# Splitting the tokenizer's weights in place, with a new order of steps and a fusing lag of four

**Trace summary.** How to read it: one execution, slowest core, us unless ns; L and a number is a source line. 1 busy time by engine, 2 the same in 40 slices (tenths; PEclk the granted TensorE clock), 3 DMA queues, 4 the chain that set the end, 5 groups by cost and what they waited for, 6 DMA issues and landing times.

```text
span 365.4 us, 7572 instructions; the slowest of 8 cores (359.8 to 365.4 us)
## 1 busy us (share of the span) xinstructions
PE 338.9 (93%) x2769; PEld 245.6 (67%) x2769; DVE 270.6 (74%) x560; ACT 260.6 (71%) x442; POOL 186.1 (51%) x223
## 2 busy tenths in 40 slices
PE   0899999997999899998999999999999998999985
PEld 0886897785787687665566766667666765665673
DVE  1789988959477676699986878868795889474543
ACT  3978758836457787787789888897889888760531
POOL 4000100008459577789985676856675666651000
PEclk9988989889699899999999999999999999999999
DMA  6958988978000012121221122212222121222001
GB/s 168 326 187 218 332 235 275 323 264 283 3 3 0 3 22 39 30 43 24 44 45 35 35 43 46 43 23 47 46 43 45 35 44 34 45 43 45 0 2 54
DMA packets 41012, 32.61 MB, mean 89 GB/s; under 512 B 34128, under 2 KB 35344, under 8 KB 40720
## 3 DMA queue, kind: packets, MB, share of 16 engines
q1 hardware_dynamic: 40976, 32.14, 33.0%
HBM read 23.77 MB, written 0.49 MB: 66 GB/s over the span
## 4 chain that ended last, share of the span: by engine, by line
PE 78%; DVE 8%; issue 5%; ACT 4%; DMA 3%; POOL 1%; POOLq 0%; DVEq 0%; SPq 0%; ACTq 0%
PE banks L852 28%; PE banks L253 15%; PE banks L523 4%; PE banks L265 4%; PE banks L815 3%; PE banks L424 2%; ACT sources L937 2%; DMA sources<-sources 2%; PE banks L803 2%; PE banks L804 2%; PE banks L802 2%; PE banks L801 2%; PE banks L805 2%; PE banks L832 2%; PE banks L833 2%
## 5 line engine op out<-in xcount | busy, mean ns | idle before, releaser
L852 PE MATMUL banks<-large,sources 128*128 128x384 bf16 x720 | 128.8, 331 | 1.9 <-DMA sources<-sources 1.6
L937 ACT ACTIVATE sources<-banks,fixed 64x384 f32<-64x384 f32 x160 | 106.6, 666 | 23.7 <-PE banks L815 21.6
L852 PEld LDWEIGHTS banks<-large,sources 128*128 128x128 bf16 x720 | 66.5, 96 | 50.6 <-DMA sources<-sources 2.2
L1111 POOL TENSOR_TENSOR sources<-sources 128x384 bf16<-128x384 f32 x80 | 70.8, 891 | 43.1 <-ACT sources L937 42.7
L253 PE MATMUL banks<-large 128*128 128x384 bf16 (+1 forms) x288 | 58.1, 368 | 10.4 <-ACT large L183 10.4
L253 PEld LDWEIGHTS banks<-large 128*128 128x128 bf16 (+1 forms) x288 | 44.0, 167 | 20.9 <-issue 10.4
L1104 POOL TENSOR_TENSOR heads<-heads,fixed 128x6 f32<-128x6 f32 x40 | 54.5, 1363 | 3.1
L994 DVE TENSOR_REDUCE heads<-heads 128x6 f32<-128x384 f32 x40 | 22.0, 550 | 25.0 <-ACT heads L924 25.0
L321 POOL TENSOR_TENSOR fixed<-fixed 128x2 f32<-128x2 f32 (+1 forms) x3 | 1.3, 422 | 75.4 <-DVE fixed L336 75.4
L666 POOL TENSOR_TENSOR large<-large 128x768 bf16<-128x768 f32 (+1 forms) x21 | 34.2, 1647 | 0.0
L832 PE MATMUL banks<-fixed,sources 128*128 128x65 bf16 x240 | 26.4, 193 | 3.6 <-POOL sources L1111 3.5
(11 more groups left out here) (173 smaller groups left out, 652.3 us busy)
## 6 DMA issues: line engine op xcount, KB each, us to landing
large<-in_wf SPq DMA_DIRECT2D x24, 384.0 KB, 9.1
large<-in_tok_w SPq DMA_DIRECT2D x9, 576.0 KB, 8.3
sources<-in_wq_t SPq DMA_DIRECT2D x1, 3072.0 KB, 21.4
large<-in_x SPq DMA_DIRECT2D x6, 384.0 KB, 9.1
kv_weights<-in_kv_w SPq DMA_DIRECT2D x1, 1536.0 KB, 13.4
sources<-sources SPq DMA_TRANSPOSE x40, 2.8
large<-in_wo SPq DMA_DIRECT2D x1, 576.0 KB, 9.2
fixed<-in_bf SPq DMA_DIRECT2D x1, 384.0 KB, 18.4
```

Of the source, the lines that this page charges most:

```text
L852: last = self.nc.tensor.matmul(self.ps_y[:, half, 0:self.HC], lhs, rhs[:, c, half * self.HC:(half + 1) * self.HC], start=c == 0 and n == 0 ...
L937: last = self.nc.scalar.activation(self.phi[sign * DH:(sign + 1) * DH, k % 2, :, head, :], self.turned_at(k)[rows, 0:self.PAIRS * P].rearr ...
L1111: self.nc.gpsimd.tensor_tensor(self.phi_lo[:, k % 2, :, head], self.phi[:, k % 2, :, head], self.phi_hi[:, k % 2, :, head], ALU.subtract). ...
```

**Old kernel.**

| what | value |
|---|---|
| median of 3 runs | 365.99 us (365.68 to 366.11) |
| profiled execution | 367.07 us; span of its slowest core 365.4 us (others from 359.8) |
| busy: TensorE, VectorE, ScalarE, GpSimd | 338.9, 270.6, 260.6, 186.1 us |
| chain that ended last | TensorE 78%, VectorE 8%, issue 5%, ScalarE 4%, DMA 3% |
| TensorE from 9 to 30, 30 to 60, 60 to 92, 92 to 130 us | busy 19.58, 30.00, 28.70, 36.46 us; granted clock 0.91, 0.87, 0.90, 0.87 |
| TensorE from 160 to 200, 300 to 330 us | busy 37.09, 27.56 us; granted clock 1.00 |
| GpSimd's first low parts of Wf (L666), eight in a row | from 84.40 us, 11.47 us long |
| TensorE's wait for VectorE (L345) ahead of the turn at 91.70 us | 2.42 us |

**Computes.**

```python
xb = 2.0 * jnp.pi * xyz[..., None] * freq_bands          # 6 bands
feat = jnp.concatenate([jnp.sin(xb), jnp.cos(xb)], axis=-1)
h = jnp.einsum('bnf,of->bno', feat.reshape(b, n, -1), W)  # 6912 -> 192
h = jnp.concatenate([h, txt], axis=1)                    # 640 rows of 192
# attention on _layernorm(h): 12 heads of 64, G = 4 sets of queries
q = einsum(x, Wq) ; q = einsum(q, Wt) + bt ; q = _ln(gelu(q), gt, betat)
out = phi(q) @ (phi(k)^T v) / (phi(q) @ sum(phi(k)) + eps)
fused = gelu(_ln(out @ Wf + bf, gf, betaf)) ; h = h + fused @ Wo + bo
# soft experts: dispatch and combine over 8 x 4 slots
h = h + experts(_layernorm(h))
```

**Change tried.** The tokenizer's weights keep a buffer each and are split in place: the upper 16 bits of each f32 word are the high part, and VectorE writes the low part over the lower 16. Of the pieces only the first and two with one middle group of weights are whole. The products with low features get two banks of their own, which the sum into h adds as a third term. The sign trick on VectorE gives way to an Abs on ScalarE. Key and value weights are split by halves, the second halves during the steps. All low parts of Wf are made by GpSimd, which begins with them after the last row is normalised. The fusing product lags four slots, with three buffers of turned outputs. The squares get a padding column that holds the epsilon. Several calls move within the steps. The core of the diff:

```diff
...
-    WHOLE = (0, 4, 8)
-    SPLIT = tuple(j for j in range(PAIRS * CUTS) if j not in (0, 4, 8))
-    SPLIT_AT = (0, 1, 4, 6, 9, 11)
-
-    def __init__(self, nc, a, arena, acc, h, sem):
-        self.nc, self.a, self.h, self.acc = nc, a, h, acc
+    FEATS, LOWS, WEIGHTS = 3, 2, PAIRS * CUTS
+
+    WHOLE = (0, 8, 11)
+    FIRST_LOW, LAST_SPLIT = (0, 2), (14, 17)
+    SPLIT_AT = (0, 1, 2, 4, 5, 7, 8, 10)
+    SPLIT_ORDER = (1, 2, 0, 3, 4, 6, 7, 8)
...
+        self.w = arena.take(self.WEIGHTS, n, DIM)
+        self.w_both = self.w.bitcast(BF16)
+        self.w_lo, self.w_hi = (self.w_both[:, :, :, part::2] for part in range(2))
+        self.acc_both = acc[:, :, 0:2 * DIM]
+        self.acc_lo, self.acc_hi = (acc[:, :, part:2 * DIM:2] for part in range(2))
...
+        self.nc.scalar.activation(feat[:, g:2 * g], feat[:, 0:g], ACT.Abs).then_inc(self.cos_ready, 1)
+        act.wait_ge(self.cos_ready, n + 1)
         self.nc.scalar.activation(feat[:, 0:g], feat[:, 0:g], ACT.Sin, scale=TWO_PI).then_inc(self.sines, 1)
         self.nc.scalar.activation(feat[:, g:2 * g], feat[:, g:2 * g], ACT.Sin, bias=self.quarter[:, 0:1],
-                                  scale=TWO_PI).then_inc(self.cosines, 1)
-
-    def high_weights(self, act, n):
-        act.wait_ge(self.w_in[n % self.WEIGHTS], 16 * (n // self.WEIGHTS + 1))
-        self.nc.scalar.activation(self.w_b[:, n, :, 0:DIM], self.w_f[:, n % self.WEIGHTS], ACT.Copy).then_inc(self.w_hi_ready, 1)
...
+            dve.wait_ge(self.lows, self.lows_before(n - self.FEATS + 1))
         nc.vector.scalar_tensor_tensor(
             out=feat[:, 0:g].rearrange("p c n -> p (c n)"),
             in0=self.xt[:, self.STEPS.index((u, c))].rearrange("p c n -> p (c n)"), scalar=self.fr[:, 2 * i:2 * i + 1],
             in1=self.near[:, n % 2].rearrange("p c n -> p (c n)"),
-            op0=ALU.mult, op1=ALU.subtract).then_inc(self.cos_ready, 1)
-        dve.wait_ge(self.cos_ready, n + 1)
-        bits = feat.bitcast(I32)
-        nc.vector.tensor_scalar(bits[:, g:2 * g], bits[:, 0:g], SIGN_BIT, None, ALU.bitwise_or).then_inc(self.reduced, 1)
+            op0=ALU.mult, op1=ALU.subtract).then_inc(self.reduced, 1)
 
     def low_weights(self, dve, n):
-        dve.wait_ge(self.w_hi_ready, n + 1)
-        self.nc.vector.tensor_tensor(self.w_b[:, n, :, DIM:2 * DIM], self.w_f[:, n % self.WEIGHTS],
-                                     self.w_b[:, n, :, 0:DIM], ALU.subtract).then_inc(self.w_lo_ready, 1)
+        j = self.SPLIT_ORDER[n]
+        dve.wait_ge(self.w_in[j], 16)
+        if j == 0:
+            dve.wait_ge(self.hi_used, 1)
+        self.nc.vector.tensor_tensor(self.w_lo[:, j], self.w[:, j], self.w_hi[:, j], ALU.subtract).then_inc(self.w_lo_ready, 1)
...
-        self.nc.vector.tensor_tensor(rows, self.acc[:, 2 * u:2 * u + 2, DIM:2 * DIM], rows, ALU.add).then_inc(self.h_done, 1)
+        self.nc.vector.tensor_tensor(rows, self.acc_lo[:, 2 * u:2 * u + 2], rows, ALU.add).then_inc(self.h_second, 1)
+        dve.wait_ge(self.h_second, u + 1)
+        low = self.low_acc[:, u, 0:2 * DIM].rearrange("p (t n) -> p t n", n=DIM)
+        self.nc.vector.tensor_tensor(rows, low, rows, ALU.add).then_inc(self.h_done, 1)
...
-                last = self.nc.tensor.matmul(self.acc[:, 2 * u + t, 0:DIM], self.low[:, m % self.LOWS, k, t * P:(t + 1) * P],
-                                             self.w_b[:, j, k, 0:DIM], start=False,
-                                             stop=n == self.ends(u) - 1 and k == self.SLOTS - 1, skip_group_check=True)
+                last = self.nc.tensor.matmul(self.low_acc[:, u, t * DIM:(t + 1) * DIM],
+                                             self.low[:, m % self.LOWS, k, t * P:(t + 1) * P], self.w_hi[:, j, k],
+                                             start=m == self.FIRST_LOW[u] and t == 0 and k == 0,
+                                             stop=n == self.LAST_SPLIT[u] and k == self.SLOTS - 1, skip_group_check=True)
...
+            pe.wait_ge(self.rows.tokenizer.h_done, kv + 1)
+        if s == TILES:
+            pe.wait_ge(self.w_lo_done, 8)
...
-    LOTS = ((0,), (1, 15, 16, 17), (2, 18), (3, 12, 19, 20), (6, 7, 8, 9, 10, 11), (4, 5), (13, 14, 21, 22, 23), (24,))
-
-    LATE = 17
+    LOTS = ((0, 1), (6, 7, 8, 9), (2, 3), (10, 11, 12, 13, 14), (4, 5), (15, 16, 17, 18, 19), (20, 21, 22, 23), (24,))
+
+    BY_VECTOR = ()
...
-    QRING, SQRING = 4, 3
+    QRING, SQRING, OTRING = 4, 3, 3
...
-    ATTEND_LAG, TURN_LAG, FUSE_LAG = 1, 2, 3
-    MOVE_Y, NORM_Y, TURN_Y, PROJECT, ADD = NO + 3, NO + 4, NO + 5, NO + 7, NO + 8
+    ATTEND_LAG, TURN_LAG, FUSE_LAG = 1, 2, 4
+    MOVE_Y, NORM_Y, TURN_Y, PROJECT, ADD = NO + 4, NO + 5, NO + 6, NO + 8, NO + 9
...
-        if k >= 2:
-            sp.wait_ge(self.s["fused"], k - 1)
-        sp.dma_start_transpose(self.ot[:, k % 2], self.os[:, k % 2]).then_inc(self.o_turned[k % 2], 16)
+        if k >= self.OTRING:
+            sp.wait_ge(self.s["fused"], k - self.OTRING + 1)
+        sp.dma_start_transpose(self.ot[:, k % self.OTRING], self.os[:, k % 2]).then_inc(self.o_turned[k % self.OTRING], 16)
...
-        self.nc.gpsimd.tensor_tensor(var, var, self.rows.eps[:, 0:self.SIX], ALU.add).then_inc(self.s["q_var"], 1)
-        pool.wait_ge(self.s["q_var"], k + 1)
...
-        FOLDS = (2, 2, 2, 1, 1, 0, 2, 2, 0, 0)
-
-        LOWS = (3, 3, 2, 2, 2, 1, 1, 1, 1, 1, 1, 2, 2, 2, 2)
+        FOLDS = (3, 1, 2, 1, 1, 1, 1, 2, 0, 0)
+
+        AHEAD = (TILES + 1, TILES + 2, TILES + 3)
+
+        LOWS = (2, 3, 3, 3, 2, 1, 1, 1, 1, 1, 1, 1, 1, 1, 1, 1, 1, 1)
...
                 tok.multiply_low(pe, PIECES - 1)
-                rows.turn(pe, 1)
-                rows.turn(pe, 2)
                 for s in range(kv.STEPS):
                     kv.project(pe, s, 0)
-                    for d in duos(s)[:1]:
+                    for d in duos(s)[:ahead(s)]:
                         wq.fold(pe, d)
                     kv.project(pe, s, 1)
-                    for d in duos(s)[1:]:
+                    if s == 0:
+                        rows.turn(pe, 1)
+                        rows.turn(pe, 2)
+                    for d in duos(s)[ahead(s):]:
...
-                rows.high_parts(act, 1)
                 tok.store_h(act, 1)
-                rows.high_parts(act, 2)
                 for s in range(kv.STEPS):
-                    kv.key_features(act, s)
-                    for d in duos(s)[:1]:
+                    if s not in AHEAD:
+                        kv.key_features(act, s)
+                    if s == TILES:
+                        kv.store_high(act, 0)
+                    for d in duos(s)[:ahead(s)]:
                         wq.high_parts(act, d)
-                    for d in duos(s)[1:]:
+                    if s == 0:
+                        rows.high_parts(act, 1)
+                        rows.high_parts(act, 2)
...
+                rows.stats(dve, 1)
+                tok.add_h(dve, 1)
                 rows.normalize(dve, 1)
                 rows.normalize(dve, 2)
-                rows.low_parts(dve, 1)
-                tok.add_h(dve, 1)
                 rows.stats(dve, 2)
-                rows.low_parts(dve, 2)
                 kv.ones(dve)
+                att.pad_squares(dve)
                 wq.split_bias(dve)
                 for s in range(kv.STEPS):
-                    for d in duos(s)[:1]:
+                    for d in duos(s)[:ahead(s)]:
                         wq.low_parts(dve, d)
                     kv.values(dve, s)
-                    for d in duos(s)[1:]:
+                    if s == 1:
+                        kv.low_weights(dve, 4)
+                        kv.low_weights(dve, 5)
+                    if s in (2, 3):
+                        kv.low_weights(dve, 4 + s)
+                    if s == TILES:
+                        kv.store_low(dve, 0)
+                    if s == 0:
+                        rows.low_parts(dve, 1)
+                        rows.low_parts(dve, 2)
...
+                pool.wait_ge(rows.norm, TILES)
                 for s in range(kv.STEPS):
-                    if s == 4:
-                        constants.root_slots(pool)
...
```

More of the change, by code:

```diff
@@ L25 @@
 HALF = 256
-SIGN_BIT = -2 ** 31
 TWO_PI = 6.283185307179586
@@ L97, with __init__ @@
     PIECES = tuple((u, i, c) for (u, c), i in itertools.product(STEPS, range(PAIRS)))
-    FEATS, LOWS, WEIGHTS = 3, 2, 3
-    WHOLE = (0, 4, 8)
-    SPLIT = tuple(j for j in range(PAIRS * CUTS) if j not in (0, 4, 8))
-    SPLIT_AT = (0, 1, 4, 6, 9, 11)
-    def __init__(self, nc, a, arena, acc, h, sem):
-        self.nc, self.a, self.h, self.acc = nc, a, h, acc
+    FEATS, LOWS, WEIGHTS = 3, 2, PAIRS * CUTS
[3 more added lines that the diff above has]
+    SPLIT_ORDER = (1, 2, 0, 3, 4, 6, 7, 8)
+    def __init__(self, nc, a, arena, acc, low_acc, h, sem):
+        self.nc, self.a, self.h, self.acc, self.low_acc = nc, a, h, acc, low_acc
         n, g = self.SLOTS, self.GROUPS
         self.xt = arena.take(2 * self.CUTS, g, HALF)
```

(124 more changed lines are left out.)

26 lines of the change are left out of this document (11 added, 15 removed).

**Effect.** Change in run time: -4.2%.

The changed kernel takes 351.12 us (median of 6 runs; the lowest 349.42), the kernel before 366.05 us beside it: a ratio of 0.958 (95% interval 0.9558 to 0.9602), 14.9 us less. Some executions of either kernel are disturbed by a lower clock on a whole die (one of these six, at 393.92 us; without it the median is 351.07); ratios and later medians leave them out.

A forecast was written before the change was run, and what follows sets the result against it. The prediction took TensorE to bound the kernel. Its terms, -2.7 (tokenizer), -4 (GpSimd held back), -3.5 (lag) and -1.5 (VectorE), summed to -11.7 us, from 366 to 354.5 us, range 350 to 360.5.

The forecast's parts named there:

- GpSimd held back: Behind the tokenizer: holding GpSimd until all rows are normalised returns 2 us of waiting and 3 of slow clock; net -4.
- The longer sum into h: Behind the tokenizer: summing three parts into h, with the value projection waiting for it, takes back about 1 us.
- The tokenizer: Tokenizer, bound by TensorE: three of six whole pieces become split, saving about 2.5 to 3 us (-2.7 in the sum).
- ScalarE just below TensorE: Tokenizer: ScalarE gains an absolute value per piece, loses six weight copies, and stays just below TensorE; no separate size.
- the other limit that the forecast feared: Some twelve slots: GpSimd's full queue becomes the limit, 0.4 us each; part of the 368 us case; slower: 0.07.
- Lag four: Fusing steps: one more buffer and a lag of four let transposes land earlier; 2.5 us, perhaps 1 more around 306.
- VectorE relieved near 170 us: Near 170 us: low parts leave VectorE's chain for GpSimd, where TensorE idled 2.9 us in all; gain 1.5 us.

The follow-up runs named there:

- three edits of the old kernel: The old kernel with weights cut off instead of rounded (366.48 us), with GpSimd's wait alone (358.92, 358.67 us), with the lag of four alone (364.63, 365.03 us).
- one of the three: The old kernel with the high part of split weights cut off instead of rounded: 366.48 us, ratio 1.0024.

**Why the prediction was right, and where it was not.**

The time, 351.12 us, lies in the forecast range (350 to 360.5 us, likeliest 354.5). The gain of 14.9 us came from three stages: 6.5 us in the tokenizer (about 2 of them because the old kernel was profiled in an execution with a low clock there), 4.6 in the key stage, 4.0 in the fusing stage (medians of the cores). The largest single cause is one line, GpSimd's wait for the last normalised row: alone in the old kernel it brought the time from 366.08 to 358.8 us (medians of three and of two executions), and without it the new kernel takes 360.03 us instead of 351.12. That is more than the medians of the key stage show, as the slowest core sets the time: in the old kernel's profiled execution it took 63.1 us for the stage, against a median of 59.8.

- **GpSimd held back (forecast: 2 us of TensorE's wait and 3 us of half clock, less 1 for the longer sum into h).** Right in mechanism. GpSimd's low parts of Wf and VectorE's normalising do not run side by side: four instructions that take 1.10 us with GpSimd idle took 4.72 us in the old kernel, and 5.42 us in the new one without the wait. TensorE stood 2.4 us for them, and on five of eight cores then ran at 0.50, its lower level of 1.2 GHz: twelve accumulations in 2.45 us instead of 1.29. With the wait the key stage fell from 59.8 us to 55.5 in the old kernel and 55.2 in the new one, so the new order of steps adds almost nothing to it. The Trainium skill, in "SBUF — State Buffer", section "Who interferes with whom", says that a `tensor_scalar` of VectorE can enter a mode that needs the ports it shares with GpSimd, and that whoever issues second then stands still for a whole instruction; the trace agrees, with 1.36 us per normalising instruction beside 1.43 us for a low part.
- **The longer sum into h (forecast: about 1 us back).** Too large: TensorE's wait for it is 1.07 us, and it was 0.88 before.
- **The tokenizer (forecast: 2.5 to 3 us, from three whole pieces that become split).** This step failed. It took TensorE for the one limit there. Putting all six whole pieces back costs the stage 1.2 us and left the time at 351.02. What was overlooked is that at full clock the old tokenizer waits for sines: 3.2 to 5.0 us on each core in three edits of the old kernel that leave this part's division of work as it was, against 0.4 us in the new kernel with the six whole pieces put back, where TensorE has the same products to do. The stage takes 66.4 to 66.7 us in those three, 63.2 us there, and 62.0 us in the changed kernel; so some 3 us came from the waits. In one of the three VectorE was busy 28.18 of 30 us, and ScalarE stood 12.6 us ahead of its sines for the sign bit that VectorE set (0.56 us on each of 18 pieces); with an Abs on ScalarE in its place it stands 1.6 us. The six weight copies (1.15 us each) that leave ScalarE make room for that Abs: with Abs on ScalarE and the copies left in place the old kernel took 369.7 us. Leaving out the copies alone was not tried, and buffers and order changed too, so how the 3 us divide stays open.
- **The tokenizer's clock.** The forecast read the busy stretch as a TensorE limit and did not ask why the granted clock was 0.87 there. It was 0.81 in three stretches of 15 us, and that made TensorE look like the limit. This is on record for the one profiled execution: on the chips of the experiments the old kernel ran without it and took 363.5 to 368.3 us all the same, with TensorE waiting for sines instead. It accounts for about 2 us of the stage (68.5 against 66.4), and the change gains as much without it: 13.5 us with the six whole pieces put back (364.57 to 351.02). The Trainium skill, in "TensorE: Matmul & The Clock Gate", section "Seeing it yourself", tells of a limiter that takes a whole die to 13/16 of its clock under dense products and holds it there while the load lasts. The value and the four cores alike agree with it; but here the low clock ended three times with TensorE still busy, and no core showed it in the nine other profiled executions.
- **ScalarE just below TensorE (forecast).** Right: 28.64 of 30 us beside TensorE's 28.88. GpSimd's fuller queue, the other limit that the forecast feared, did not bind either: TensorE's waits for its low query features were 1.9 to 4.8 us a core from 120 to 322 us in the old kernel and are 1.0 us in the new one. Which part of the change did this was not tried.
- **Lag four (forecast: 3.5 us, as transposes land before their fusing step).** Right that these waits go, wrong in size. The row of 2.78 us that the forecast priced is the transposing DMA itself; TensorE ran a fusing step beside it and idled 0.11 us. In all, TensorE waited 1.4 to 2.9 us a core for transposes in the old kernel (1.6 on the slowest). Alone in the old kernel the lag gave 364.63 and 365.03 us, not to be told from 363.9 to 367.3: the transposes' waits went, and those for low query features grew to 4.6 us on the slowest core. In the new kernel the loss of the fourth slot costs 6.3 us: 4.3 us of waiting for a low part of Wf that GpSimd makes late, 1.9 us for transposes, and half clock behind them. So its larger part, which the forecast did not name, is that it lets GpSimd start 4.4 us later and take all the low parts.
- **VectorE relieved near 170 us (forecast: 1.5 us).** From 160 to 200 us TensorE is busy 1.9 us longer on the slowest core, which fits; but the wait for VectorE there, 1.5 us, stood on that core alone, and it was not tried alone. The fusing stage gained 4.0 us, where lag and relief together had been forecast at 5.

So the sum came out 3.2 us short. The key stage was right in mechanism and near in size by its median (4.6 us against 4), though the wait is worth more than that on the slowest core; the tokenizer's term was read off the wrong engine and too small; the fusing stage came near its forecast partly by luck, since the lag's term was priced from a row that was no wait.

**What to carry to other kernels.**

Ask of every GpSimd operation which VectorE instructions it meets in time: holding back work that has slack, by one wait, was worth more here than all the splitting of weights. A DMA in the chain that ended last is not yet a wait of TensorE: look at what TensorE does meanwhile (here it idled 0.11 of 2.78 us). A stretch in which TensorE shows busy at a low granted clock does not prove that TensorE is the limit; look at the next engine's busy share, and at an execution at full clock. Two parts of a change can be worth more together than apart (here the wait is worth 7.3 us alone and 8.9 in the new kernel, the lag nothing clear alone and 6.3 in the new kernel), so undo each in the new kernel and make each alone in the old one.

**What the hardware showed that was not expected.**

- A granted clock of 0.81 on all cores of a die in stretches (of 9 to 20 us on the second die, 15 us on the first) in one execution, and in none of the nine other profiled ones.
- The same wait of 2.4 us ahead of the same turn left one core at 1.00 and others at 0.50: the twelve accumulations behind it took 1.45 us on core 3 and 2.66 us on core 0 in the timeline of the old kernel.
- In the tail of the changed kernel the cores part by their time at half clock: one spends 13.8 us of its tail at 0.50 and takes 31.0 us, another 0.8 us and takes 27.0. That is 4 us of the slowest core's span which no stage of the change touches.
